# The last residual, normalization, gating and expert layers as one pipeline over groups of tiles; lists and tables built while the features load

## What was changed

Ahead of the first block: the features are loaded in seven chunks of seven tiles, issued by ScalarE, and the first stage no longer waits for them. Statistics and moments move behind the tables, in the second stage, for one chunk at a time; the normalized tiles are now written by ScalarE (`rstd * x + shift`). The store of `h0_rows` moves along. In the first block's stage, DVE signals that gathers may begin ahead of clearing ACC instead of after it.

In the last block: two stages become one. The tiles are cut into groups of 3, 4 and then 7. In round r, DVE does residual, statistics and normalization of group r, TensorE turns and gates group r-1 and runs the layers of group r-2, in steps of one tile of layers with up to two tiles of the others. Gate scores go to a corner of the one PSUM tile pT, and the top two are chosen for a group at a time. The loops are written out with fixed addresses. The turned tile is copied once (to ACC) and no longer to HT as well; scores are no longer copied.

```diff
@@ first stage @@
-  sp.dma_start(X[:, 0:FULL, :], a["x"][0:FULL * P, :]...).then_inc(s_x, 16)
+  for c in range(XCH):            # on ScalarE's queue, XCH = 7
+      act.dma_start(X[:, t0:t1, :], a["x"][t0 * P:t1 * P, :]...).then_inc(s_x[c], 16)
   # DVE
-  dve.wait_ge(s_x, 32)
-  all_stats(dve, s_stat)
-  ln_moments(loc, s_var)
-  ln_rstd(loc, s_root)
-  each_tile(dve, lambda t, k: ln_apply(ACC[...], X[...], ...).then_inc(s_h0, 1), UNROLL)
   rows_ready(loc, s_rows, s_rowsf)
   copy_lists(dve, s_turned, s_copied)
@@ second stage (tables): DVE, behind the tables @@
+  for c in range(XCH):
+      dve.wait_ge(s_x[c], 32 if c == XCH - 1 else 16)
+      for t in range(c * UNROLL, (c + 1) * UNROLL):
+          nc.vector.bn_stats(stats[:, t, :], X[:, t, :]).then_inc(s_stat, 1)
+      dve.wait_ge(s_stat, (c + 1) * UNROLL)
+      ln_group(loc, c * UNROLL, (c + 1) * UNROLL)      # seven small operations
+      dve.sem_inc(s_var, 1)
+      if c:
+          normal(c - 1)                                # rstd and shift
+  normal(XCH - 1)
@@ second stage: ScalarE and SyncE @@
+  nc.scalar.activation(ACC[:, t, 0:D], X[:, t, :], ACT.Identity, bias=shift[:, t:t + 1],
+                       scale=rstd[:, t:t + 1]).then_inc(s_h0, 1)
+  sp.dma_start(h0_rows[...], ACC[:, t0:t1, 0:D]).then_inc(s_h0st, 16)      # by chunks
@@ first block @@
+  loc.link(nc.vector.memset(G[:, :, D:D + 1], 1.0))
+  dve.sem_inc(s_ready, 1)
   loc.tick(nc.vector.memset(ACC[:], 0.0))
   loc.tick(nc.vector.tensor_copy(iota_p, iota_n[:]))
-  loc.tick(nc.vector.memset(base[:, 0], 0.0))
-  loc.link(nc.vector.memset(G[:, :, D:D + 1], 1.0))
-  dve.sem_inc(s_ready, 1)
+  loc.link(nc.vector.memset(base[:, 0], 0.0))
@@ last block @@
+  TG = (3, 4) + (UNROLL,) * ((NT - 7) // UNROLL)
+  def round_plan(r):
+      fin, tg, ffn = tail_tiles(r), tail_tiles(r - 1), tail_tiles(r - 2)
+      steps = max(len(ffn), -(-len(fin) // 2), -(-len(tg) // 2))
+      return fin, tg, ffn, steps, -(-len(fin) // 2) - 1, -(-len(tg) // 2) - 1
   # TensorE
+  for r in range(1, NTG + 2):
+      ...
+      for s in range(steps):
+          one, two = tg[2 * s:2 * s + 1], tg[2 * s + 1:2 * s + 2]
+          now = ffn[s:s + 1]
+          for u in one: turn(u, r - 1)
+          for t in now: second_layers(t)
+          for u in one: gate(u, r - 1)
+          for u in two: turn(u, r - 1)
+          for t in now: first_layers(t + 1)
+          for u in two: gate(u, r - 1)
+          for t in now: third_layers(t)
   # ScalarE, in each step
+          for u in tg[2 * s:2 * s + 1]: turned_in(u)
+          for t in ffn[s:s + 1]: second_layers(t)
+          if fin and s == sf + 1: root(r)              # Sqrt
+          if tg and s == sg + 1: exp_scores(r - 1)     # Exp
+          if tg and s == sg + 2: exp_pair(r - 1)       # Exp
+          for u in tg[2 * s + 1:2 * s + 2]: turned_in(u)
+          for t in ffn[s:s + 1]: first_layers(t + 1)
   # DVE, in each step
+          for t in fin[2 * s:2 * s + 2]: scale(t, r), add(t), moments(t)   # by kind, two at a time
+          if fin and s == sf: variance(r)
+          for t in ffn[s:s + 1]: outputs(t)
+          if tg and s == sg: gates_a(r - 1)
+          if fin and s == sf + 1: normal(r)
+          if tg and s == sg + 1: gates_b(r - 1)        # the top-two chain
+          if tg and s == sg + 2: gates_c(r - 1)
```

More of the change, by code:

```diff
@@ L142, in build @@
         s_gath_l1 = [sem(f"s_gath_l1_{k}") for k in range(R)]
-        s_sent = [sem(f"s_sent{k}") for k in range(7)]
-        s_got = [sem(f"s_got{k}") for k in range(7)]
+        XCH = NT // UNROLL
+        s_x = [sem(f"s_x{k}") for k in range(XCH)]
         s_sort = [sem(f"s_sort{k}") for k in range(4)]
@@ L268, in build @@
                 pV = ps("pV", [P, 512])
-                s_x = sem("s_x")
                 s_pads = sem("s_pads")
@@ L328, in _ @@
                     def _(act):
-                        ln_root(act, s_var, s_root)
+                        assert NT % UNROLL == 0 and FULL == NT - 1
+                        for c in range(XCH):
+                            t0, t1 = c * UNROLL, min((c + 1) * UNROLL, FULL)
+                            act.dma_start(X[:, t0:t1, :], a["x"][t0 * P:t1 * P, :].rearrange("(t p) d -> p t d", p=P))\
+                                .then_inc(s_x[c], 16)
+                        act.wait_ge(s_const, 1)
+                        act.dma_start(X[0:REST, FULL, :], a["x"][FULL * P:N, :]).then_inc(s_x[XCH - 1], 16)
                     @block.vector
@@ L551, in build, with _ @@
             s_tabs = sem("s_tabs")
+            s_stat = sem("s_stat1c")
+            s_var = sem("s_var1c")
+            s_root = sem("s_root1c")
+            s_norm = sem("s_norm1c")
+            s_h0 = sem("s_h01c")
+            s_h0st = sem("s_h0st1c")
             s_dve = sem("s_dve1c")
+            shift = sb("shift", [P, NT])
             with nc.Block() as block:
+                @block.sync
+                def _(sp):
+                    for c in range(XCH):
+                        t0, t1 = c * UNROLL, (c + 1) * UNROLL
+                        sp.wait_ge(s_h0, t1)
+                        sp.dma_start(h0_rows[t0 * P:t1 * P, :].rearrange("(t p) d -> p t d", p=P), ACC[:, t0:t1, 0:D])\
+                            .then_inc(s_h0st, 16)
+                    sp.wait_ge(s_h0st, 16 * XCH)
+                @block.scalar
+                def _(act):
+                    for c in range(XCH):
+                        act.wait_ge(s_var, c + 1)
+                        ln_group_root(c * UNROLL, (c + 1) * UNROLL).then_inc(s_root, 1)
+                        if c:
+                            apply_h0(act, c - 1)
+                    apply_h0(act, XCH - 1)
                 @block.gpsimd
@@ L621, in _, with normal @@
                     loc.link(nc.vector.tensor_single_scalar(pair_end[:], pair_end[:], 1, op=ALU.arith_shift_right))
+                    def normal(c):
+                        v = slice(c * UNROLL, (c + 1) * UNROLL)
+                        dve.wait_ge(s_root, c + 1)
+                        ln_group_rstd(loc, v.start, v.stop)
+                        loc.link(nc.vector.scalar_tensor_tensor(out=shift[:, v], in0=mean[:, v], scalar=-1.0,
+                                                                in1=rstd[:, v], op0=ALU.mult, op1=ALU.mult))
+                        dve.sem_inc(s_norm, 1)
+                    for c in range(XCH):
+                        dve.wait_ge(s_x[c], 32 if c == XCH - 1 else 16)
+                        for t in range(c * UNROLL, (c + 1) * UNROLL):
+                            nc.vector.bn_stats(stats[:, t, :], X[:, t, :]).then_inc(s_stat, 1)
+                        dve.wait_ge(s_stat, (c + 1) * UNROLL)
+                        ln_group(loc, c * UNROLL, (c + 1) * UNROLL)
+                        dve.sem_inc(s_var, 1)
+                        if c:
+                            normal(c - 1)
+                    normal(XCH - 1)
         def gather_supers(pool, rows, G, width, s_gath, s_item, s_seen, ring, free):
@@ L1981, in build @@
                 sb, ps, sem = make(ctx)
+                TG = (3, 4) + (UNROLL,) * ((NT - 7) // UNROLL)
+                NTG = len(TG)
+                TF = [sum(TG[:g]) for g in range(NTG + 1)]
+                assert TF[-1] == NT
+                INS = 8
                 gW = sb("gW", [P, KD, FE])
                 gb = sb("gb", [P, FE])
[L1984 to L1994, removed]
-                prio = sb("prio10", [P, FE])
-                pT = [ps(f"pT10{i}", [P, 512]) for i in range(DEEP)]
-                pG = [ps(f"pG10{i}", [P, 512]) for i in range(2)]
+                RS = sb("RS", [P, UNROLL, HEADS])
+                T1 = sb("T1", [P, 4, D])
+                IN = sb("IN10", [P, INS, D])
+                SC = sb("SC10", [P, UNROLL, FE])
+                SC2 = sb("SC210", [P, UNROLL, FE])
+                eq = sb("eq10", [P, UNROLL, FE])
+                km = sb("km10", [P, UNROLL])
+                mx = sb("mx10", [P, 2, UNROLL])
+                sel = sb("sel10", [P, 2, UNROLL, FE])
+                pr = sb("pr10", [P, 2, UNROLL])
+                prio = sb("prio10", [P, FE])
+                S1 = sb("S1", [P, HS, P])
+                E1 = sb("E1", [P, FE, P])
+                S2 = sb("S2", [P, P])
+                E2 = sb("E2", [H2 + 1, FE, P])
+                pT = ps("pT10", [P, 512])
+                pS1 = ps("pS111", [P, HS, P])
+                pE1 = ps("pE111", [P, FE, P])
+                pS2 = ps("pS211", [P, 512])
+                pE2 = ps("pE211", [P, FE, P])
+                pSo = ps("pSo11", [P, 512])
+                pEo = [ps(f"pEo11{i}", [P, 2, D]) for i in range(2)]
                 s_w = sem("s_w10")
@@ L2007, in build, with tail_tiles @@
                 s_ht = sem("s_ht10")
[L2008 to L2013, removed]
-                s_dve = sem("s_dve10")
+                s_gate = sem("s_gate10")
+                s_scread = sem("s_scread10")
+                s_e1 = sem("s_e110")
+                s_e2 = sem("s_e210")
```

(214 more changed lines are left out.)

244 lines of the change are left out of this document (65 added, 179 removed).

## The computation

```python
x = x + gnn_mean(layernorm(x), edges)      # neighbour mean, one dense layer
x = x + moe_top2_of_8(layernorm(x))
x = x + gat_8_heads(layernorm(x), edges)   # attention; division by the sums of each head at the end
x = x + ffn(layernorm(x)):
    all_out = [relu(relu(x @ eW1 + eb1) @ eW2 + eb2) @ eW3 + eb3  for 4 experts]   # 128, 64, 256 wide
    shared  =  relu(relu(x @ sW1 + sb1) @ sW2 + sb2) @ sW3 + sb3                   # 256, 128, 256 wide
    gates   = softmax(x @ gW + gb); top 2 of 4, softmax over the two
    return shared + sum of the two chosen experts by weight
```

## Where the time went without the edit

| | us or share |
|---|---|
| median of three runs | 3641.34 |
| the profiled execution | 3640.77 |
| its span | 3639.0 |
| PE busy | 2782.9 (76%) |
| DVE busy | 1826.4 (50%) |
| ACT busy | 1131.4 (31%) |
| POOL busy | 1722.6 (47%) |

### Profiler output for the unedited kernel

How to read it: one execution, slowest core, us unless ns; L and a number is a source line. 1 busy time by engine, 2 the same in 40 slices (tenths; PEclk the granted TensorE clock), 3 DMA queues, 4 the chain that set the end, 5 groups by cost and what they waited for, 6 DMA issues and landing times. The chain is left out here.

```text
span 3639.0 us, 56893 instructions
## 1 busy us (share of the span) xinstructions
PE 2782.9 (76%) x13194; PEld 2293.0 (63%) x13195; DVE 1826.4 (50%) x4258; ACT 1131.4 (31%) x4199; POOL 1722.6 (47%) x1811
## 2 busy tenths in 40 slices
PE   1477788888875899999996727777667777638999
PEld 0356666666653788888885525555555555538998
DVE  5324454454457111111112758888788878773444
ACT  0001110000011222222221435555555555524444
POOL 0677777777770232222222077777777777200000
PEclk9988888898887899999998858888888888857999
DMA  5333333333330222222222544333333333100000
GB/s 175 92 105 110 110 112 112 110 110 109 110 108 19 81 85 83 84 87 83 86 85 63 180 110 109 106 106 106 106 106 104 107 106 105 41 18 10 20 20 20
DMA packets 152212, 327.43 MB, mean 90 GB/s; under 512 B 38743, under 2 KB 89905, under 8 KB 147938
## 3 DMA queue, kind: packets, MB, share of 16 engines
q0 software_dynamic: 85824, 236.38, 23.1%
q1 hardware_dynamic: 59762, 83.04, 6.9%
q10 hardware_dynamic: 6480, 6.42, 0.5%
HBM read 286.42 MB, written 41.40 MB: 90 GB/s over the span
## 5 line engine op out<-in xcount | busy, mean ns | idle before, releaser
L633 POOL DMA_INDIRECT G<-g_rows,srcT x784 | 744.8, 950 | 393.5 <-issue 237.7
L633 POOL DMA_INDIRECT G<-h_rows,srcT x784 | 753.7, 961 | 252.0 <-issue 237.8
L817 PE MATMUL pS<-G,O 128*128 x2336 | 568.6, 407 | 144.7 <-SPq L804 106.7
L1728 PE MATMUL pS<-G,O 128*128 x2336 | 625.6, 430 | 43.2 <-DVE O L1876 32.6
L817 PEld LDWEIGHTS pS<-G,O 128*128 128x128 f32 x2336 | 475.8, 205 | 233.9 <-issue 155.7
L1728 PEld LDWEIGHTS pS<-G,O 128*128 128x128 f32 x2336 | 483.3, 210 | 180.3 <-issue 68.5
L1793 ACT ACTIVATE G<-G 128x32 f32<-128x32 f32 x2352 | 503.2, 307 | 0.0
L1386 ACT ACTIVATE HE<-pH,b1s 128x256 f32<-128x256 f32 x432 | 204.9, 474 | 583.4 <-PE pH L1361 583.4
L1361 PE MATMUL pH<-XT,w1s 128*128 128x256 f32 x1728 | 383.8, 380 | 1.4 <-SPq L1332 1.4
L1371 PE MATMUL pY<-w2s,HE 128*128 128x256 f32 x1728 | 381.9, 379 | 0.0
L1361 PEld LDWEIGHTS pH<-XT,w1s 128*128 128x128 f32 x1728 | 329.6, 191 | 46.9 <-issue 1.8
(11 more groups left out here) (301 smaller groups left out, 3391.2 us busy)
## 6 DMA issues: line engine op xcount, KB each, us to landing
w1s<-in_W_dram SPq DMA_DIRECT2D x16, 1024.0 KB, 5.2
w2s<-in_W_dram SPq DMA_DIRECT2D x16, 1024.0 KB, 7.8
G<-h_rows,srcT POOLq DMA_INDIRECT x784, 2.8
Y<-y_rows SPq DMA_DIRECT2D x49, 256.0 KB, 4.4
G<-g_rows,srcT POOLq DMA_INDIRECT x784, 2.8
g_rows<-OUT SPq DMA_DIRECT2D x49, 132.0 KB, 2.4
h_rows<-ACC SPq DMA_DIRECT2D x7, 896.0 KB, 5.5
X<-in_x_dram SPq DMA_DIRECT2D x1, 6144.0 KB
```

Of the source, the lines that this page charges most:

```text
L633: pool.indirect_dma_start(out=G[:, c % (ring * Q), 0:width], out_offset=None, in_=rows, in_offset=bass.IndirectOffsetOnAxis(ap=srcT[:, c:c ...
L817: mm = nc.tensor.matmul(pS[k][:, 0:W], O[:, k, q, :], G[:, bass.ds((s % R0) * Q + q, 1), :].rearrange("p a d -> p (a d)"), start=(q == 0), ...
L1728: mm = nc.tensor.matmul(pS[:, bass.ds((w % BANKS) * BANK, NR)], O[:, k, q, :], G[:, bass.ds((s % R) * Q + q, 1), 0:NR].rearrange("p a d -> ...
```

## On the chip

The edit saved 1.6% of the run time.

| | before | after |
|---|---|---|
| first comparison, median us (runs) | 3641.02 (3639.1 to 3643.8, 4) | 3585.55 (3576.32 to 3590.16, 4) |
| ratio, 95% interval | | 0.9844 [0.9823, 0.9865] |
| the profiled execution and its span | 3640.77, 3639.0 | 3576.32, 3574.6 |
| first gather of the first block | 102.6 | 95.8 |
| last gather of the attention | 3124.1 | 3114.7 |

The kernel is 55.5 us faster, where the forecast sum was 70 us. The profiled execution of after is a quick one, 9 us under its median; the last three lines say where its 64 us come from: 55 in the last block, 9.4 ahead of it.

The account below looks back on a forecast made before the run. Between the two changed stretches the gathers set the pace and pass on a shifted start; the tail is bounded by TensorE-filled layers. 3641 less 56 (tail) less 14 (front) gives 3571 us, range 3545 to 3600.

Parts of the forecast that it names:

- The tail: Last block from 3180 us: engines taking turns would overlap, 403 us against 459, 56 us less.
- The layers as a floor: Last block: the expert layers, nearly filled by TensorE, stay in line at about 333 us.
- Turning and gating at half the cost when mixed in: Last block: TensorE's some 66 us at clock 0.50 should cost half at the full clock, 33 us.
- Waits of the in-order streams: Last block: ScalarE awaits its second Exp ahead of the next Relu, stalling TensorE 3 us in five rounds, 15 us.
- The start: Last block: groups of three and four tiles scaled, normalized and gated, about 22 us in line.
- The front: Ahead of the first block's gathers: 11 us from the memset and 3 us more, 14 us gained in all.
- the memset behind the first gather: First block's start: the 10.84 us memset of ACC moves behind the first gather at 102.61, gaining 11 us.
- lists built in DVE's idle time: Front: the lists' work moves into DVE's 21.6 us idle on the load; part of 3 us more gained.
- the applying on ScalarE: Front: applying the statistics, 15.9 us on DVE, goes to ScalarE; part of 3 us more gained.
- statistics and chains by chunk: Front: seven small chains of moments cost some 10 us more than one; statistics come after the tables.
- the lists would share the load's bandwidth: Front: the lists now share bandwidth with the feature load; no separate size, counted within the 3 us more gained.
- The way to a slower kernel: Last block: clock stays 0.50 in the mixed expert layers, some 300 us more, about 3870 us; slower given 0.03.

## Looking back

### Why the prediction was right, and where it missed

**The main cause of the outcome** is the overlap in the last block: with that block alone changed, the kernel took 3590.28 us against 3641.1, 50.8 of the 55.5 us. With all the new code but the overlap undone (layers held back until every group is gated) it took 3660.38 us, 75 us more than the kernel after and 19 more than before. Before, DVE worked alone for 57 us, then came 70 us of turning, gating and choosing with TensorE at 1.2 GHz, then 328 us of layers; after, all of it takes 399.3 us. The forecast, 3571 us with a range of 3545 to 3600, named this mechanism and held; the two halves were both forecast too large, by 5 us in the last block and 7 ahead of the first.

**The tail, forecast 56 us, measured 50.8.** The terms:
- The layers as a floor: forecast 333 us, measured 327.9 from the first layer to the end before and 327.2 in the run without overlap. Near enough, 5 us too long.
- Turning and gating at half the cost when mixed in: forecast 33 us. TensorE's busy time rose by 41.2 us over the layers alone (361.82 less 320.63); before it was 58.1 us busy in that stage at a granted clock of 0.50, and after the clock is 1.00 from 3300 us on. Right in kind, 8 us short in size; some of TensorE's work ran at a lower clock, as the two stretches with long waits have a mean of 0.74. Of the 41.2 us, 4.6 lie in the start, which has a term of its own below.
- Waits of the in-order streams: forecast 15 us, 3 in each of five rounds, for a Relu held up behind the second Exp. The trace has this very wait, TensorE's second layer on ScalarE's Relu behind that Exp, four times at 1.33 us in the full rounds. The waits came out as 22 us behind the start, but mostly elsewhere: 8.8, 2.8 and 2.2 us in the ramp, where DVE has seven tiles to prepare while TensorE has layers of three or four. With groups of 3, 4, 5, 6 and then 7 tiles the 8.8 became 5.1 us. So the term missed its place: the full rounds were forecast at 3 us each and wait 1.33, and the ramp was left out.
- The start, forecast 22 us until layers run: from the block's first instruction at 3175.3 us to the first layer at 3191.0 it took 15.7, with 3.0 us in it in which DVE waited for the load of the gate's bias. This paid for most of the two misses above, which was luck and not part of the working. With 4.6 us of turning and gating counted once, the measured terms are 15.7, 328, 36.6 and 22, some 3 us over the block's 399.3.
- In all the block takes 399.3 us for 403 forecast, and took 454.5 for 459, which was counted from 3180 us, 4.5 ahead of its first instruction: in the profiled executions 55 us less, by the medians of the run with this block alone 50.8.

**The front, forecast 14 us, measured 7.2: here a step failed.** The forecast was 11 us for the memset behind the first gather and 3 more for lists built in DVE's idle time, with the applying on ScalarE. The first holds: with that order alone changed, the kernel took 3630.14 us, 11.0 less, first gather at 90.1 us for 102.6. The second had the wrong sign: with the whole front the first gather is at 95.3 us and the gain 7.2: the rest of the front loses 3.8 us by the times, whose intervals overlap, and 5.2 by the first gather.

The step that failed is the end of the stage: the sum counted the applying as taken off DVE and put ScalarE's share of it, and the store behind it, at nothing. DVE did end earlier, at 83.2 us for 87.4, 4.2 us where 3 were forecast: it applies no tiles (15.9 us less), but statistics and chains by chunk take some 10 us more, as forecast (28.8 for 18.3, some of it waiting), and it starts 1.2 us later. But the next stage begins when all engines have ended. An order that ends in lists hides the store of `h0_rows` behind DVE's work on them, as before; the new order ends in statistics, ScalarE applies its last fourteen tiles from 82.73 to 89.72 us, the last store is issued at 89.74 us, and the next stage begins at 94.5, where it began 0.9 us after DVE's last operation before. DVE stands idle for 11.44 us.

The idle time at the start did not serve either, though that the lists would share the load's bandwidth was seen. The DMA engines moved some 330 GB/s from 10 to 27 us; the lists, 4 to 5 us from issue to landing before, took 9 to 15, and landed at 27.0 us, when DVE before had the features since 25.8. So no list was worked on while the features loaded. Whether the front would gain with the applying left on DVE, or with the features ahead of the lists, was not run.

ScalarE needs 3.55 us for applying to seven tiles, 0.51 each, where DVE had 15.9 us for 49, 0.32 each. The Trainium skill, "ScalarE: Activation LUTs", section "What ACT_TABLE_LOAD costs", has an ACTIVATE at 186 ns plus 0.833 ns an element and about 93 ns for each per-partition operand; two such operands and 256 elements make an estimate of 585 ns. The trace agrees: 586 ns mean for one.

The same section gives 1283 ns for a table load and adds a drain, 2.66 us in all for a switch. The trace shows the load (1.28 us, at 3191.44 in the kernel after, 0.02 us behind the end of the operation before it), and the Exp behind it starts at 3192.73, with no drain between them; here a switch is 1.3 us.

**The way to a slower kernel** that was named, the clock staying at 0.50 when turning and gating are mixed into the layers, did not come: from 3300 to 3500 us the granted clock was 1.00, 2.4 GHz. It was a fair fear, as TensorE was busy all of the time from 3260 to 3280 us before and held at 1.2 GHz. The Trainium skill, "TensorE: Matmul & The Clock Gate", section "Why this matters for your kernels", warns that idle gaps between bursts of matmuls bring the lower clock back; the trace agrees: the stretch from 3220 to 3230 us, most of it the 8.8 us wait, has a mean clock of 0.59, and the next ten us 0.90, after 1.00 from 3200 to 3220.

### What to carry to other kernels

Where stages of different engines stand in a row, take as the floor of the merged stage the busy time of the engine that was filled in the longest of them, plus what the others add to that same engine (here 320.6 and 41.2 of 399.3 us); the loss here is in the start and the ramp, where the first groups give the filled engine little to do while a large group is prepared. Ahead of a stage paced by gathers, look for anything that delays the first gather and is not needed by it: one order of two memsets was worth 11 us alone, and the whole reworked front with it 7. Before work is moved into an engine's idle time at the start, ask what that idle time waits for, and what the old order was hiding at its end, here a store. A stage that ends when all engines have ended is not shorter for one of them being done sooner: DVE gained 4.2 us and the stage lost 6.2.

### What the runs showed of the hardware

- TensorE was granted 1.2 GHz (0.50) for the whole of the turning and gating stage, which it entered after 62 us of idle time, though it was busy 56.60 of 67 us in it, and 20.00 of 20 us in its middle; mixed with the layers, the same work ran at 2.4 GHz (1.00 from 3300 to 3500 us). Held apart from the layers in the new block, it stayed at 0.50 for 150 us again. What in it keeps the clock low is not shown.
- An earlier first gather is passed on whole through 990 us of gathers that pace the block: 6.8 us earlier at the first and 7.3 at the last, though DVE's first one-hot (the selection matrix that a matmul sums with) came 6.3 us later (109.7 for 103.4) and TensorE's first matmul 2.3 us later (117.2 for 114.9).
- Of after, eight executions lay between 3573.63 and 3590.16 us, a wider spread than before's own (3635.98 to 3647.04 over all comparisons). From the first gather of the first block to the last of the attention, code that the change leaves alone but for one memset, the profiles of all the kernels here took 3017.4 to 3025.0 us.
